# Rotary tables scaled once a layer on VectorE instead of once a tile on GpSimd

## What was changed

`scale_ropes` moves from GpSimd to VectorE and from once a tile to once a layer. The scaled tables of all eight tile positions are kept in one buffer (128 x 4 x 8 x 64), and eight multiplications of 128 x 8 x 32 fill it at the start of the step whose tile s + 2 opens a layer; one VectorE wait for their end follows. VectorE no longer waits for GpSimd's tables. The factors are loaded in one order instead of two (two DMAs a layer instead of six), because the swapped halves are now read by address. In the full attention, a 128 x 2048 intermediate lies in the new buffer instead of the weight buffer.

```diff
--- before.py
+++ after.py
@@ -118,7 +118,7 @@
 
         ident = sb("ident", [P, P])
         rope = sb("rope", [P, 4, TPB, DH])
-        ropes = [sb(f"ropes{i}", [P, 4, DH]) for i in range(2)]
+        ropes = sb("ropes", [P, 4, TPB, DH])
         identb = sb("identb", [P, P], BF16)
         mask = sb("mask", [P, NWIN], BF16)
         maskf = sb("maskf", [P, 2, NWIN])
@@ -133,7 +133,7 @@
         lng = sb("lng", [P, 2])
         lnb = sb("lnb", [P, 2])
         b1 = sb("b1", [P, 2, 6])
-        qks = sb("qks", [P, 2, 4, DH])
+        qks = sb("qks", [P, 2, 2, DH])
 
         xT = sb("xT", [P, BATCH, SEQ + 1])
         sq = sb("sq", [P, 2, 2, HEADS, RH])
@@ -295,7 +295,7 @@
                 sp.dma_start(to[odd:odd + WIN, 0, :, :], back[odd:odd + WIN, 1, :, :]).then_inc(done, 16)
 
         zero_row = const[1:2, 384 + 4 * TPB * DH:384 + 4 * TPB * DH + HALF]
-        AW = 11
+        AW = 7
 
         def load_attention_weights(sp, layer):
             i, s, of = layer % 2, sem("attn_weights%d" % (layer % 2)), layer % DEPTH
@@ -305,11 +305,8 @@
                 for x in range(2):
                     r0 = DH * (e ^ x)
                     sp.dma_start(wo[i][r0:r0 + DH, 4 * e:4 * e + 4, :], rows[x, e, :, :, :]).then_inc(s, 16)
-            for w, name in enumerate(("q_scale", "k_scale")):
-                f = W[name][of, :]
-                sp.dma_start(qks[:, i, 2 * w, :], f.partition_broadcast(P)).then_inc(s, 16)
-                sp.dma_start(qks[:, i, 2 * w + 1, 0:RH], f[RH:DH].partition_broadcast(P)).then_inc(s, 16)
-                sp.dma_start(qks[:, i, 2 * w + 1, RH:DH], f[0:RH].partition_broadcast(P)).then_inc(s, 16)
+            sp.dma_start(qks[:, i, 0, :], W["q_scale"][of, :].partition_broadcast(P)).then_inc(s, 16)
+            sp.dma_start(qks[:, i, 1, :], W["k_scale"][of, :].partition_broadcast(P)).then_inc(s, 16)
 
         UW = 12
 
@@ -647,19 +644,29 @@
             at = Counts(c)
             part, mixed = at.part, at.mixed
 
+            def scale_ropes(layer):
+                dve.wait_ge(sem("attn_weights%d" % (layer % 2)), 16 * AW * (layer // 2 + 1))
+                for w in range(2):
+                    for tr in range(2):
+                        for i in range(2):
+                            o = ropes[:, 2 * w + tr, :, RH * i:RH * i + RH]
+                            f = qks[:, layer % 2, w, RH * (i ^ tr):RH * (i ^ tr) + RH]
+                            e = dve.tensor_tensor(o, rope[:, 2 * w + tr, :, RH * i:RH * i + RH],
+                                                  f.unsqueeze(1).broadcast_to([P, TPB, RH]), ALU.mult)
+                            e.then_inc(sem("ropes_scaled"), 1)
+                dve.wait_ge(sem("ropes_scaled"), 8 * (layer + 1))
+
             def rotate(n, q):
 
                 w, a = q // 2, q % 2
                 dve.wait_ge(sem("squared"), part(n, "squared", q))
                 if on(n - 1) and a == 0:
                     dve.wait_ge(sem("qk_rotated"), part(n - 1, "qk_rotated", w))
-                if q == 0:
-                    dve.wait_ge(sem("ropes_scaled"), part(n, "ropes_scaled"))
                 src = bank[QK_BANK[q]][:, :].rearrange("p (h d) -> p h d", d=RH)
                 for tr in range(2):
                     dst = (turn1[:, w, a, :, :], turn2[:, w, 1 - a, :, :])[tr]
                     i = a ^ tr
-                    tab = ropes[n % 2][:, 2 * w + tr, RH * i:RH * i + RH]
+                    tab = ropes[:, 2 * w + tr, n % TPB, RH * i:RH * i + RH]
                     e = dve.tensor_tensor(dst, src, tab.unsqueeze(1).broadcast_to([P, HEADS, RH]), ALU.mult)
                 e.then_inc(sem("turned"), 1)
 
@@ -715,6 +722,8 @@
                 u, t, o, v, z = s + 2, s, s - 1, s - 3, s - 4
                 if s >= NT:
                     feed_forward(s)
+                if on(u) and u % TILES == 0:
+                    scale_ropes(DEPTH * c + u // TILES)
                 if on(t):
                     dve.wait_ge(sem("scores"), part(t, "scores"))
                     both = psum[:, S_BANK[0]:S_BANK[0] + 2, :].rearrange("p a b -> p (a b)")
@@ -793,15 +802,6 @@
                                    r.unsqueeze(1).unsqueeze(3).broadcast_to([P, 2, HEADS, RH]),
                                    ALU.mult).then_inc(sem("qk_rotated"), 1)
 
-            def scale_ropes(n):
-                layer = DEPTH * c + n // TILES
-                if n % TILES == 0:
-                    pool.wait_ge(sem("attn_weights%d" % (layer % 2)), 16 * AW * (layer // 2 + 1))
-                if on(n - 2):
-                    pool.wait_ge(sem("turned"), part(n - 2, "turned", 3))
-                pool.tensor_tensor(ropes[n % 2][:, :, :], rope[:, :, n % TPB, :], qks[:, layer % 2, :, :],
-                                   ALU.mult).then_inc(sem("ropes_scaled"), 1)
-
             def add(n, w):
                 pool.wait_ge(sem("turned"), part(n, "turned", 2 * w + 1))
                 t1 = turn1[:, w, :, :, :].rearrange("p a h d -> p (a h d)")
@@ -827,8 +827,6 @@
                         pool.wait_ge(sem("unit_normed"), part(v - 1, "unit_normed"))
                     pool.tensor_scalar(off[:, :], mv[:, 0:1], rn[:, 32:33], -1.0, ALU.mult, ALU.mult).then_inc(
                         sem("unit_offset"), 1)
-                if on(u + 1):
-                    scale_ropes(u + 1)
 
             for s in range(FIRST_STEP, FIRST_STEP + STEPS):
                 step(s)
@@ -1167,7 +1165,7 @@
         at_low = [flat(V[2][:, :, :, :]), flat(aT[:, :, :])]
         at_max = flat(gel[:, :, :])[:, 0:2 * 512].rearrange("p (s q) -> p s q", s=2)
         at_oT = [gT[:, 0, :], gT[:, 1, :]]
-        at_o = wqkv[1][:, 0:TILES * D].rearrange("p (t f) -> p t f", f=D)
+        at_o = flat(ropes[:, :, :, :]).rearrange("p (t f) -> p t f", f=D)
         at_all = flat(rope[:, :, :, :])
         at_res = flat(turn1[:, :, :, :, :]).rearrange("p (t f) -> p t f", f=D)
         at_w = flat(qT[:, :, :])
```

## What the kernel has to compute

```python
for i in range(DEPTH):                       # 6
    x = attn_layer(shift_tokens(x), Wqkv[i], q_scale[i], k_scale[i], Wo[i]) + x
    x = ffn_layer(shift_tokens(x), ln_g[i], ln_b[i], W1[i], b1[i], W2[i], b2[i]) + x

def attn_layer(x, Wqkv, qs, ksc, Wo):
    q, k, v = (sh(t) for t in jnp.split(x @ Wqkv, 3, -1))
    q = l2norm(q) * qs                       # qs, ksc: 64 factors of the layer
    k = l2norm(k) * ksc
    q = q * cos * scale + rotate_half(q) * sin * scale
    k = k * cos * inv + rotate_half(k) * sin * inv
    out = local_attention(q, k, v)
    return out.transpose(0, 2, 1, 3).reshape(b, n, INNER) @ Wo
```

## The kernel as it stood

| | before |
|---|---|
| median of 3 runs | 4176.68 us (4172.52 to 4192.77) |
| the profiled execution, its own time | 4192.77 us |
| its span in the profile | 4191.0 us |
| TensorE busy | 3889.0 us, 93% |
| VectorE busy | 3325.7 us, 79% |
| ScalarE busy | 2738.3 us, 65% |
| GpSimd busy | 2224.0 us, 53% |
| mean granted TensorE clock | 0.954 |

### Profiler output for the unedited kernel

The page is one execution under the profiler, slowest core; times in us unless marked ns, Lnnn a source line. Parts: engine busy times, 40 slices in busy tenths (PEclk is TensorE's granted clock), DMA queues, the critical chain, the costliest instruction groups (busy, mean ns, idle before and its releaser), DMA issues.

```text
span 4191.0 us, 151735 instructions
## 1 busy us (share of the span) xinstructions
PE 3889.0 (93%) x65521; PEld 2420.0 (58%) x65521; DVE 3325.7 (79%) x6608; ACT 2738.3 (65%) x4940; POOL 2224.0 (53%) x1394
## 2 busy tenths in 40 slices
PE   6999999999999999589999999999999976999995
PEld 3666666666666666356666666666666654333333
DVE  7988888888878887588888888888888865777725
ACT  4777777777767676167767777777777742466642
POOL 5766666666666665077666666666666631000000
PEclk9999999999999999799999999999999987799967
DMA  3112121121121211012211211212111110000000
GB/s 102 40 35 56 42 55 38 41 56 40 35 56 40 56 39 41 22 28 45 52 39 40 56 36 43 55 41 56 35 40 38 37 26 1 1 1 1 1 1 10
DMA packets 138055, 154.50 MB, mean 37 GB/s; under 512 B 74392, under 2 KB 97320, under 8 KB 135728
## 3 DMA queue, kind: packets, MB, share of 16 engines
q1 hardware_dynamic: 137392, 144.81, 15.0%
HBM read 36.71 MB, written 1.05 MB: 9 GB/s over the span
## 4 chain that ended last, share of the span: by engine, by line
PE 64%; DVE 24%; issue 6%; ACT 4%; POOL 0%; DVEq 0%; SPq 0%; POOLq 0%; DMA 0%; ACTq 0%
PE psum L380 10%; DVE turn L663 9%; PE psum L449 8%; PE psum L391 8%; PE psum L416 6%; DVE den L743 5%; PE psum L441 4%; PE psum L369 4%; DVE nmax L721 4%; PE psum L1294 3%; PE psum L462 3%; PE psum L1282 3%; PE psum L469 3%; PE psum L479 3%; PE psum L1284 2%
## 5 line engine op out<-in xcount | busy, mean ns | idle before, releaser
L663 DVE TENSOR_TENSOR turn<-psum,ropes 128x512 f32<-128x512 f32 x1536 | 938.6, 672 | 31.2 <-ACT sq L554 27.0
L808 POOL TENSOR_TENSOR turn<-turn 128x1024 f32<-128x1024 f32 x384 | 904.5, 2377 | 30.9 <-DVE turn L663 30.7
L554 ACT ACTIVATE sq<-psum 128x512 f32<-128x512 f32 x768 | 455.9, 594 | 545.9 <-PE psum L369 545.9
L369 PE MATMUL psum<-wqkv,xT 128*128 128x512 f32 x1536 | 770.1, 624 | 8.8 <-DVE turn L663 7.2
L820 POOL TENSOR_TENSOR scratch<-scratch,rden 128x1024 f32<-128x1024 f32 x192 | 365.6, 1904 | 703.7 <-DVE rden L746 703.7
L792 POOL TENSOR_TENSOR qkr<-turn,rn 128x1024 f32<-128x1024 f32 x384 | 727.9, 1918 | 17.3 <-DVE rn L684 17.2
L391 PEld LDWEIGHTS psum<-ident,qkr 128*128 128x128 f32 x3072 | 328.7, 141 | 336.3 <-ACT kT L563 156.2
L391 PE MATMUL psum<-ident,qkr 128*128 128x128 f32 x3072 | 466.1, 285 | 8.6 <-POOL qkr L792 7.7
L380 PE MATMUL psum<-wqkv,xT 128*64 128x512 f32 x1536 | 420.4, 626 | 50.4 <-DVE turn L663 37.5
L689 DVE TENSOR_REDUCE ss<-sq 128x16 f32<-128x1024 f32 x384 | 448.0, 1207 | 0.0
L428 PEld LDWEIGHTS psum<-scratch,Vs 64*64 64x64 f32 (+1 forms) x12288 | 329.3, 135 | 199.3 <-issue 197.0
(11 more groups left out here) (191 smaller groups left out, 6519.9 us busy)
## 6 DMA issues: line engine op xcount, KB each, us to landing
Vs<-V SPq DMA_DIRECT2D x384, 128.0 KB
Vs<-V SPq DMA_DIRECT2D x768, 64.0 KB
wqkv<-in_L_ffn_Wqkv_dram SPq DMA_DIRECT2D x12, 1536.0 KB
wo<-in_L_ffn_Wo_dram SPq DMA_DIRECT2D x48, 128.0 KB
zs<-Y SPq DMA_DIRECT2D x192, 31.8 KB
w<-in_L_ffn_W_dram SPq DMA_DIRECT2D x12, 341.0 KB
zs<-Y SPq DMA_DIRECT2D x168, 0.2 KB
w<-in_L_ffn_W_dram SPq DMA_DIRECT2D x12, 128.0 KB
```

Of the source, the lines that this page charges most:

```text
L369: pe.matmul(bank[b][:, :], xT[:, n // TPB % 2, bass.ts(n % TPB, P)], wqkv[n // TILES % 2][:, INNER * w:INNER * w + INNER].rearrange("p (h ...
L554: act.activation(sq[:, q // 2, q % 2, :, :], bank[QK_BANK[q]][:, :].rearrange("p (h d) -> p h d", d=RH), ACT.Square).then_inc(sem("squared ...
L663: e = dve.tensor_tensor(dst, src, tab.unsqueeze(1).broadcast_to([P, HEADS, RH]), ALU.mult)
L808: pool.tensor_tensor(t1, t1, turn2[:, w, :, :, :].rearrange("p a h d -> p (a h d)"), ALU.add).then_inc(sem("added"), 1)
```

## On the chip

The kernel now needs 0.68% more time.

| | before | changed |
|---|---|---|
| median of 5 runs | 4175.89 us (4158.35 to 4192.77) | 4202.99 us (4201.45 to 4204.4) |
| ratio, 95% interval | | 1.0068 (1.0053 to 1.0084) |
| the profiled execution, its own time | 4192.77 us | 4212.23 us |
| its span | 4191.0 us | 4210.4 us |
| VectorE / GpSimd busy | 3325.7 / 2224.0 us | 3375.6 / 2092.4 us |

What follows compares the result with a forecast made beforehand. The stacks were taken as a chain through TensorE (64%) and VectorE (24%). Ten blocks at about 2.1 us gave 21 us, the start blocks cancelled; the sum was written 4177 + 22 = 4199 us, 8 in 10 between 4183 and 4212.

Steps and rivals of the forecast that it cites:

- GpSimd is off the path: In the two stacks: removing 192 GpSimd multiplications of 727 ns, 140 us, only adds idle time; at best a few us return.
- Eight multiplications take 2.8 us: VectorE's table block ahead of the wait for the scores: eight multiplications of about 0.42 us, spaced by 0.34 us, take 2.8 us.
- Slack of 0.66 us, and nothing absorbs the rest: At ten blocks inside a running stack: VectorE's 0.66 us wait for scores absorbs part; about 2.1 us each remains, 21 us.
- the 0.93 us: Later in the block's step: TensorE was said to wait 0.93 us for VectorE's rotation.
- TensorE goes on at its speed: Behind the ten running-stack blocks: only the unabsorbed 2.1 us each was counted, 21 us; no change of TensorE's speed was mentioned.
- The shorter load list and the freed GpSimd return one to two us, against the blocks at the starts: The two blocks at stack starts cost 1 to 2 us together, cancelled by what GpSimd and the shorter load list return.
- The way to the other side: In the 192 steps: GpSimd's results 0.73 us earlier might save 0.2 us each, 38 us, giving about 4160 us; no separate chance.

## Review

### Why the prediction was right in its total and wrong in its terms

The main cause of the measured 27 us is the ten blocks of eight VectorE multiplications that stand inside a running stack. With them left out and all else of the change kept, the kernel took 4145 us against 4203 us, 49 to 58 us less (by the ratios to the kernel before, and by the medians). It was then 0.48% faster than the kernel before, 20 us, which is what the rest of the change is worth. The forecast was +22 us, 4199 us, and the time came out 4 us from it, but by luck: the sum was made of a cost less than half of the measured one and of a return put at nearly nothing that was 20 us. Two errors of opposite sign met. (The terms of the sum add up to 21 us, ten times 2.1; the 22 is a slip of no weight.) "Late" below is how much later a step begins than in the kernel before, read in one trace of each kernel.

**GpSimd is off the path: right for the steps of the stacks.** It was said that 192 GpSimd products of 727 ns were worth nothing because GpSimd was idle in every step. Its idle time before the softmax scaling rose from 703.7 to 879.5 us, and with a product of the same size put back on it the last tile was 30.4 us late against 31.5 us in the changed kernel. That kernel's median, though, was 11 us above the changed kernel's (18 us by the ratios), and where that arose stays open.

**Eight multiplications take 2.8 us: right for the instructions, wrong for the place.** At the start of the kernel, with GpSimd idle, the block took 2.76 us. In the running stack it took 4.37 us. The failed step is that I timed the block alone: it was put at the moment when GpSimd runs its two scalings of the rotated queries and keys. The first multiplication began 0.35 us behind the second scaling and lasted up to 2030 ns, to the end of GpSimd's running instruction, instead of 410. Moved 4 us down in the same step, behind GpSimd, none of the 96 took more than 422 ns. The Trainium skill, page "SBUF — State Buffer", section "Who interferes with whom", states that a VectorE instruction with two SBUF inputs contends with a GpSimd instruction that reads SBUF, that the contention is an exclusive lock, and that the order of issue decides who blocks; the 2030 ns, behind a scaling that had begun earlier, agree. I took the price from instructions with two SBUF inputs that ran while GpSimd was idle, and the rotation, which does overlap GpSimd freely (626 to 693 ns), reads one input from PSUM. A row of the kernel before carried the warning (ns min/median/max):

```profile
L761 DVE TENSOR_SCALAR ss<-ss x192: 181/814/867, 42.7 to 3384.4; 128x32 f32<-128x32 f32 x192
```

A VectorE instruction that can be done in 181 ns took some 800 in 176 of 192 steps, and each of the 176 ended 20 to 60 ns behind a GpSimd addition (L808) that was running when it began.

**Slack of 0.66 us, and nothing absorbs the rest: right.** 4.37 - 0.66 = 3.71 us; every one of the ten opening steps was 3.65 to 3.68 us late. One reading beside it was wrong: the 0.93 us that I took for a wait of TensorE is idle time of its weight load in the step after, and the matmuls behind it did not pause. TensorE's matmuls had no wait for the rotation in either step, so the lateness made a new one.

**TensorE goes on at its speed: missed.** I let the lateness pass through unchanged. TensorE stopped for 2.20 us, after 15 us without a pause, and again for 0.91 us, and from the first stop on it ran at 1.2 GHz instead of 2.4 GHz for 6.9 us: two matmuls took 1.72 us instead of 1.12, four took 1.98 us instead of 1.08, and the next step was 1.4 to 2.9 us later still, 22 us over the ten. Where the block was shorter by the held-off 1.6 us, and the stops 1.35 and 1.50 us, the clock fell at only five of the ten. The Trainium skill, page "TensorE: Matmul & The Clock Gate", section "What's actually happening", calls the lower level the default and activity what releases the engine from it; here both levels are seen, the clock's share being 0.80 over the 17.3 us from the end of the first stop and 1.00 in the same step before.

**The shorter load list and the freed GpSimd return one to two us, against the blocks at the starts: missed.** I weighed the list at the kernel's start alone. It counts in every layer: four DMAs fewer stand ahead of the six that pair the values, and TensorE waits for these (1.99 us before and 0.88 us after in one layer, 21.6 and 6.3 us over the kernel). In the execution traced before, four of nine such waits were followed by a clock fall, none after. With the short list alone in the kernel before, the early steps of the layers gave back 30 us, the same as with the whole change. In the medians it is less, as the traced execution of before was its slowest: the change without its blocks is 20 us faster than before, the short list alone 15 us by the medians, with an interval that reaches from 24 us faster to 4 us slower. With the four loads put back the kernel took 4217 us, 14 us more (26 us by the ratios). How often the clock falls behind such a wait was not settled.

**The way to the other side: wrong.** I named GpSimd's earlier results as the way in which the kernel might become faster. They returned nothing that the traces show, and even cost: at the end of each stack one residual update on VectorE met GpSimd's scaling, which began earlier, and took 2.1 and 1.9 us instead of 0.8; 2.5 us in all, gone when GpSimd had its old product again. The load list was the route that I should have named.

A placement in VectorE's idle time was half a cure. The same multiplications, put where VectorE stood idle for 3 us, gave a ratio to before of 1.0044 instead of 1.0068, and in the traces 28 us late from the blocks instead of 59. GpSimd's scalings began beside them and held them off, so that the block of seven positions took 5.95 us.

### What to carry to other kernels

Before moving work from GpSimd to VectorE, look at what GpSimd does at that very moment: here a multiplication with two inputs in SBUF cost its own 0.4 us plus what was left of GpSimd's instruction, 1.6 us, and idle time beside a busy GpSimd was not free. A stop of TensorE costs more than its length if its clock falls behind it (here 3.7 us became 5.9). A change that drops a few small DMAs must be followed to whatever is issued behind them on the same queue, in every layer.

### What the runs showed of the hardware that I had not expected

Eight back-to-back VectorE multiplications of 128x32, begun 0.2 us ahead of two GpSimd multiplications of 128x1024, took 4.36 us, while GpSimd's two took 3.89 us, 0.1 us more than alone (3.79): in this meeting nearly all of the waiting fell on VectorE, although it had begun first. A VectorE instruction of 128x32 with one input and constants took 181 ns at its shortest and 814 ns in the median, beside a GpSimd addition. Stops of 1.35 and 1.50 us with 1.12 us of matmuls between them came with a fall of TensorE's clock, in or just behind the second stop, at five places and without one at five others of the same kernel.
